# A graph network on one Trainium2 core: a node's own share of the convolution moved from GpSimd to TensorE

**Profile.** The page is one execution under the profiler, slowest core; times in us unless marked ns, Lnnn a source line. Parts: engine busy times, 40 slices in busy tenths (PEclk is TensorE's granted clock), DMA queues, the critical chain, the costliest instruction groups (busy, mean ns, idle before and its releaser), DMA issues.

```text
span 3499.6 us, 45116 instructions
## 1 busy us (share of the span) xinstructions
PE 1775.1 (51%) x9272; PEld 1497.0 (43%) x9273; DVE 1821.3 (52%) x7586; ACT 974.3 (28%) x2606; POOL 2088.5 (60%) x1834
## 2 busy tenths in 40 slices
PE   7403343433345666566666666666666666664000
PEld 2102333333344545455555555555555555553000
DVE  9994222222227999844444444444444444443996
ACT  8980011111124555511111111111111111111333
POOL 0005776443305555377777777777777777777442
PEclk9755666666667777776666666666666777666555
DMA  1392343232214555333333333333333333334785
GB/s 57 140 389 85 121 129 117 99 102 85 99 48 178 192 190 194 140 65 60 60 60 59 58 59 59 60 59 60 60 59 59 60 59 60 59 60 105 277 320 212
DMA packets 224957, 386.25 MB, mean 110 GB/s; under 512 B 35400, under 2 KB 137148, under 8 KB 224908
## 3 DMA queue, kind: packets, MB, share of 16 engines
q0 software_dynamic: 94080, 102.86, 16.6%
q1 hardware_dynamic: 95656, 180.38, 15.2%
q10 hardware_dynamic: 35172, 102.51, 7.4%
HBM read 231.48 MB, written 154.13 MB: 110 GB/s over the span
## 4 chain that ended last, share of the span: by engine, by line
POOL 38%; issue 27%; DVE 19%; PE 6%; DMA 5%; ACT 2%; DVEq 1%; POOLq 0%; ACTq 0%; SPq 0%
POOL osum L473 16%; POOL got_a L459 10%; POOL got_b L459 8%; PE acc L635 5%; POOL dense L488 4%; DVE stats L1293 2%; DMA osum<-total,give 2%; DVE stats L1214 2%; DMA dense<-y_dram,list_i 2%; DVE dense L1001 2%; DVE dense L1246 2%; DVE dense L1206 1%; ACT dense L865 1%; DVE dense L1002 1%; DVE tmp L1169 1%
## 5 line engine op out<-in xcount | busy, mean ns | idle before, releaser
L488 POOL DMA_INDIRECT dense<-y_dram,list_i x392 | 371.3, 947 | 572.7 <-DVE list_i L1103 285.7
L473 POOL DMA_INDIRECT osum<-total,give x392 | 622.0, 1587 | 126.4 <-issue 118.6
L689 PE MATMUL bank<-w_sb,in_t 128*128 128x128 f32 x2352 | 487.3, 398 | 165.3 <-ACT in_t L833 165.3
L689 PEld LDWEIGHTS bank<-w_sb,in_t 128*128 128x128 f32 x2352 | 466.1, 307 | 204.0 <-ACT in_t L833 157.2
L635 PE MATMUL acc<-dense,got_a 128*128 x1568 | 298.8, 377 | 461.3 <-issue 327.6
L635 PEld LDWEIGHTS acc<-dense,got_a 128*128 128x128 f32 x1568 | 288.5, 288 | 472.1 <-issue 472.1
L1119 DVE TENSOR_SCALAR got_a<-iota_h,dense 128x128 f32<-128x128 f16 x784 | 174.2, 294 | 571.5 <-PE acc L635 570.5
L459 POOL DMA_INDIRECT got_a<-x_dram,take_a x392 | 376.7, 961 | 143.1 <-issue 114.6
L459 POOL DMA_INDIRECT got_b<-x_dram,take_b x392 | 372.2, 950 | 119.5 <-issue 119.2
L1274 DVE RECIPROCAL rstd<-dev 128x4 f32<-128x4 f32 x98 | 17.4, 178 | 728.4 <-ACT dev L840 728.4
L673 PE MATMUL bank<-ident,got_a 128*128 128x128 f32 x392 | 140.0, 367 | 469.8 <-DMA got_b<-x_dram,take_b 468.9
(11 more groups left out here) (194 smaller groups left out, 3589.3 us busy)
## 6 DMA issues: line engine op xcount, KB each, us to landing
dense<-in_x SPq DMA_DIRECT2D x96, 512.0 KB, 6.5
osum<-zeros SPq DMA_DIRECT2D x49, 512.0 KB
agg<-dense ACTq DMA_DIRECT2D x98, 256.0 KB, 2.1
ea<-in_edge_attr SPq DMA_DIRECT2D x97, 256.0 KB, 3.0
y_dram<-dense ACTq DMA_DIRECT2D x48, 512.0 KB, 8.4
dense<-agg SPq DMA_DIRECT2D x48, 512.0 KB, 5.3
x_dram<-dense ACTq DMA_DIRECT2D x48, 512.0 KB, 5.5
dense<-x_dram SPq DMA_DIRECT2D x48, 512.0 KB, 5.4
```

The costliest lines, as they stand in the source:

```text
L473: nc.gpsimd.indirect_dma_start(table, bass.IndirectOffsetOnAxis(give[g][:, k:k + 1], 0), total[g][:, k, :], None, bounds_check=None, oob_i ...
L488: nc.gpsimd.indirect_dma_start(ring[:, i % RING * D:(i % RING + 1) * D], None, y_dram, bass.IndirectOffsetOnAxis(list_i[:, i:i + 1], 0), b ...
L689: nc.tensor.matmul(bank[7][:, k, :], in_t[w][:, k, :], w1_sb[:, w, :], start=k == 0 and w == 0, stop=False, skip_group_check=True)
```

**Old kernel.**

| what | before |
|---|---|
| median of three runs | 3503.7 us |
| profiled execution: time, span | 3501.36 us, 3499.6 us |
| busy over the span: PE, DVE, ACT, POOL | 51%, 52%, 28%, 60% |
| W0 products of the dense stage (L657): TensorE instructions, first and last start | 784, 1077.0 and 1472.1 us |
| GpSimd in the dense stage, median: L500, L506 | 1039 ns, 1284 ns, 98 of each |
| ScalarE's copy of a bank of sums out of PSUM (L759), median | 585 ns, 98 of them |

**Computes.**

```python
dinv = rsqrt(1 + in_degree)                       # one number per node
# L0: out[v] = dinv[v] * sum over edges (u->v) of dinv[u]*x[u]  +  dinv[v]^2 * x[v]
conv = (segment_sum(x[src]*dinv[src], dst) * dinv + x * dinv**2) @ W0 + b0
x1   = layernorm(x + relu(conv))
h    = concat(x1[src], x1[dst], edge_attr) @ W1 + b1
x2   = segment_sum(relu(layernorm(h) * gamma + beta), src)
out  = layernorm(x1 + x2)
```

**Modification.** The own share `dinv^2 * xin` is now added on TensorE. ScalarE builds `diag(dinv^2)` for each block from the identity (`own_d`, in place of `scale_d`), and TensorE accumulates `ain^T @ I + xin^T @ diag(dinv^2)` in PSUM, which is the transposed input of the W0 product. The neighbours' sums are scaled by `dinv` as they leave PSUM in the gather stage, by four instructions in place of one copy. GpSimd does nothing in the dense stage. VectorE squares `dinv` once.

```diff
-            def add_d(q, i):                       # GpSimd, the whole function and its loop
-                nc.gpsimd.tensor_tensor(self_in[h][:, :, :], xin[k][:, part, :],
-                                        dinv[:, bass.ds(u * HALF, HALF)].unsqueeze(2).to_broadcast([P, HALF, D]),
-                                        ALU.mult).then_inc(d_self, 1)
-                nc.gpsimd.tensor_tensor(ain[k][:, part, :], ain[k][:, part, :], self_in[h][:, :, :],
-                                        ALU.add).then_inc(d_add, 1)
...
             def turn_d(q, i):
                 k, h, u = q // 2, q % 2, i * 2 * SLOTS + q
-                pe.wait_ge(d_scaled, u + 1)
+                pe.wait_ge(d_own, u + 1)
+                if h == 0:
+                    pe.wait_ge(d_sums[k], i * 16 + 16)
+                    pe.wait_ge(d_x[k], i * 16 + 16)
                 since(pe, d_turned, u - 1)
                 for j in range(HALF):
-                    last = nc.tensor.transpose(bank[h][:, j, :], ain[k][:, h * HALF + j, :], ident[:, :])
+                    nc.tensor.matmul(bank[h][:, j, :], ain[k][:, h * HALF + j, :], ident[:, :], start=j == 0,
+                                     stop=False, skip_group_check=True)
+                    last = nc.tensor.matmul(bank[h][:, j, :], xin[k][:, h * HALF + j, :], own_part[h][:, j, :],
+                                            start=False, stop=True, skip_group_check=True)
                 last.then_inc(d_turn, 1)
...
-                nc.scalar.copy(drop[k][:, :, :], bank[k][:, :, :]).then_inc(m_out, 1)
+                for a in range(HALF):
+                    last = nc.scalar.activation(drop[k][:, a, :], bank[k][:, a, :], ACT.Copy,
+                                                scale=dinv[:, bass.ds(n * HALF + a, 1)])
+                last.then_inc(m_out, 1)
...
-            def scale_d(q, i):
-                k, h, u = q // 2, q % 2, i * 2 * SLOTS + q
-                act.wait_ge(d_add, u + 1)
+            def own_d(q, i):
+                h, u = q % 2, i * 2 * SLOTS + q
+                since(act, d_turn, u - 1)
                 for j in range(HALF):
-                    rows = ain[k][:, h * HALF + j, :]
-                    last = nc.scalar.activation(rows, rows, ACT.Copy, scale=dinv[:, bass.ds(u * HALF + j, 1)])
-                last.then_inc(d_scaled, 1)
+                    last = nc.scalar.activation(own_part[h][:, j, :], ident[:, :], ACT.Copy,
+                                                scale=dinv2[:, bass.ds(u * HALF + j, 1)])
+                last.then_inc(d_own, 1)
...
+            nc.vector.tensor_tensor(dinv2[:, :], dinv[:, :], dinv[:, :], ALU.mult)
...
             def residual(q, i):
-                since(dve, d_self, u + 1)
                 dve.wait_ge(d_prod, u + 1)
```

More of the change, by code:

```diff
@@ L153, in program @@
         root = sb("root", [P, cols])
+        dinv2 = sb("dinv2", [P, cols])
         dense = sb("dense", [P, 3 * SLOTS * ROWS, D])
@@ L173, in program @@
         tile_is = [rows_of(at, steps) for at in (129, 136, 80, 87)]
-        self_in = [sb(f"self_in{h}", [P, HALF, D]) for h in range(2)]
+        own_part = [sb(f"own_part{h}", [P, HALF, P]) for h in range(2)]
         turned = [sb(f"turned{h}", [P, HALF, P]) for h in range(2)]
@@ L243, in program @@
         d_sums, d_x, d_st = sems("d_sums", SLOTS), sems("d_xin", SLOTS), sems("d_st", SLOTS)
-        d_self, d_add, d_scaled, d_turn, d_turned, d_prod, d_pre = (
-            sem(n) for n in ("d_self", "d_add", "d_scaled", "d_turn", "d_turned", "d_prod", "d_pre"))
+        d_own, d_turn, d_turned, d_prod, d_pre = (
+            sem(n) for n in ("d_own", "d_turn", "d_turned", "d_prod", "d_pre"))
         d_step, d_stat, d_dev, d_rstd, d_shift, d_x1, d_x1_act = (
@@ L491, in _ @@
                     bounds_check=None, oob_is_err=True).then_inc(m_got[i % LANDING], 16)
-            def add_d(q, i):
-                k, h, u = q // 2, q % 2, i * 2 * SLOTS + q
[L496 to L499, removed]
-                nc.gpsimd.tensor_tensor(self_in[h][:, :, :], xin[k][:, part, :],
-                                        dinv[:, bass.ds(u * HALF, HALF)].unsqueeze(2).to_broadcast([P, HALF, D]),
-                                        ALU.mult).then_inc(d_self, 1)
-                if h == 0:
-                    pool.wait_ge(d_sums[k], i * 16 + 16)
-                pool.wait_ge(d_self, u + 1)
-                nc.gpsimd.tensor_tensor(ain[k][:, part, :], ain[k][:, part, :], self_in[h][:, :, :],
-                                        ALU.add).then_inc(d_add, 1)
-            over(pool, units, 2 * SLOTS, (0, add_d))
             for k in range(SLOTS):
@@ L822, in store_d @@
                     act.dma_start(node_rows(x1_dram, c), dout[k][0:held(c), :, :]).then_inc(d_st[k], 16)
-            over(act, units, 2 * SLOTS, (3, scale_d), (2, turned_d), (-1, normal_act(0)), (-2, normal_act(1)),
+            over(act, units, 2 * SLOTS, (3, own_d), (2, turned_d), (-1, normal_act(0)), (-2, normal_act(1)),
                  (0, dev_d), (-3, store_d))
```

**Forecast.** The prediction took VectorE, partly waiting for GpSimd, as the dense stage's bound before and TensorE after: 97 units of 3.56 us, 345 in place of 395 us, 50 less, against some 6 us lost, giving 3460 us, range 3438 to 3495.

**Effect.** Change in run time: -2.4%.

The changed kernel takes 3419.26 us (median of 4 runs, 3418.14 to 3423.16) beside 3503.92 us for the kernel before (4 runs, 3503.26 to 3505.69): a ratio of 0.976, with a 95% interval of 0.9743 to 0.9777, or 84.7 us less. The profiled execution took 3418.76 us with a span of 3417.0 us.

What follows compares the result with a forecast made beforehand.

Steps and rivals of the forecast that it cites:

- VectorE's long instructions are waits for GpSimd: Dense stage before the change: an 8-column addition lasting 1.25 us was read as VectorE held until GpSimd's operation ends.
- it falls to about 5 us per chunk: Dense stage: with GpSimd taken out, VectorE should fall from 8.1 to about 5 us per chunk.
- TensorE becomes the bound: Dense stage: a unit's four transposes become eight f32 products, sixteen instructions, so TensorE sets the pace at 7.1 us per chunk.
- the clock rises to its upper level: Dense stage: TensorE hardly pauses, so its clock should hold near 2.4 GHz.
- The slow case: Dense stage: TensorE granted 1.2 GHz mostly, 6.1 us per unit, stage 592 us, time about 3700 us; slower by over 0.2%: 0.10.
- the size of TensorE's work for one unit: Dense stage: 2.14 us for sixteen new instructions, 1.07 for eight, about 0.35 for the bias, 3.56 us in all.
- a dense stage 50 us shorter: 97 units of 3.56 us are 345 us in place of 395, and the edge stage starts that much earlier.
- allowance of 6 us for scaled evictions and pauses: Some 6 us lost together to scaled evictions in the gather stage, mostly hidden, and TensorE's waits between units.

**Why the time fell by 85 us and not by 44.**

The main cause is that VectorE is no longer held up by GpSimd. Before, VectorE was the bound of the dense stage with about 8.2 us per chunk of 1024 nodes in mid-stage, of which about 3.3 us were waiting behind GpSimd's four operations: with those cut short, the same chunk took 4.9 us. When GpSimd's two operations per unit were put back into the changed kernel, on constants and with nobody waiting for their results, it took 3505.4 us beside 3507.5 us for the kernel before: the gain of 84.7 us was gone in full.

- The forecast that VectorE's long instructions are waits for GpSimd, and that it falls to about 5 us per chunk, was right. With GpSimd's operations cut to 8 of 128 columns in the old kernel, a chunk took 4.9 us and the program 3354.5 us, although each step of the chain was still there. The Trainium skill ("SBUF — State Buffer", section "Who interferes with whom") says that the port pair shared by VectorE and GpSimd is an exclusive lock, and that a VectorE instruction with two inputs in SBUF contends with a GpSimd instruction that reads SBUF. The traces agree: an addition of 8 columns, both inputs in SBUF, lasted 1.24 us beside a GpSimd operation of 1.30 us, and 0.17 us alone. In the changed kernel VectorE was busy 38.75 of 50 us, 4.9 us per chunk of 6.4.
- The forecast that TensorE becomes the bound was right: it is busy 50.00 of 50 us in mid-stage, and with the product of `xin` and the diagonal matrix left out of the changed kernel, it took 3358.4 us in place of 3419.3.
- The forecast that the clock rises to its upper level was right: granted 1.00, 2.4 GHz, from 1080 to 1350 us, with TensorE busy without a pause, where it was 0.74 before with TensorE busy 32.90 of 50 us. The slow case, at 1.2 GHz and 3700 us, did not arise; its sum took 1.85 us for eight instructions where the row that it names lists 1.91, but to the start of the bias that group took 1104.87 - 1103.03 = 1.84 us.
- The step that failed is the size of TensorE's work for one unit, which is half a chunk. The forecast of 3460 us was a dense stage 50 us shorter and 6 us lost elsewhere. For a unit it took 3.56 us: 1.07 us for eight instructions, read from one group of the kernel before, twice that for the sixteen new ones, and 0.35 us for the bias. Measured are 0.98 + 1.89 + 0.32 = 3.19 us. Over 97 units the difference of 0.37 us is 36 us of the 41 us by which the forecast of 3460 us was too high. Two things were wrong in it. First, the group that was read is of the slower of two kinds (PEld is the weight load):

```profile
1106.93 0.97 PEld L657 LDWEIGHTS acc<-w_sb,turned 128*128 128x128 f32 x8
...
1258.94 0.97 PEld L657 LDWEIGHTS acc<-w_sb,turned 128*128 128x128 f32 x8
1259.04 1.06 PE L657 MATMUL acc<-w_sb,turned 128*128 128x128 f32 x8
1260.03 0.38 PE L659 MATMUL acc<-bias_row,ones_row 3*128 3x512 bf16 x1
```

These are groups of the kernel before. In the one that the forecast read, the first weight load began 0.02 us before the first product (1106.95 us), and the group took 1.07 us to the start of its bias; in the other it began 0.10 us before, and the group took 1260.03 - 1259.04 = 0.99 us. The changed kernel shows both kinds side by side, 0.99 us in an unbroken stream and 1.09 us for its last group:

```profile
1385.03 0.97 PEld L646 LDWEIGHTS acc<-w_sb,turned 128*128 128x128 f32 x8
1385.14 1.06 PE L646 MATMUL acc<-w_sb,turned 128*128 128x128 f32 x8
...
1386.13 0.39 PE L648 MATMUL acc<-bias_row,ones_row 3*128 3x512 bf16 x1
1386.44 0.97 PEld L646 LDWEIGHTS acc<-w_sb,turned 128*128 128x128 f32 x8 [0.23 <-issue]
1386.45 1.16 PE L646 MATMUL acc<-w_sb,turned 128*128 128x128 f32 x8
...
1387.54 0.38 PE L648 MATMUL acc<-bias_row,ones_row 3*128 3x512 bf16 x1
```

Second, the sixteen new instructions were counted as two such groups, and they run as one: fourteen of them take 1202.68 - 1201.11 = 1.57 us, 0.11 us each. Of the 0.37 us, 0.25 lie in the sixteen, 0.09 in the W0 product and 0.03 in the bias. What makes a weight load late was not tried.

- The other 5 us are the allowance of 6 us for scaled evictions and pauses, of which 86.0 - 84.7 = 1.3 us were used: the stage between the first and the last W0 product got 86.0 us shorter and the program 84.7. The gather stage ended 3.0 us later; by the trace the scaled evictions, 1.14 us in place of 0.59, make most of that, but they were not tried apart. Against that, TensorE's first instruction of the dense stage came 1.3 us earlier (1072.57 in place of 1073.86 us), since it no longer waits for GpSimd and ScalarE. In mid-stage there are no pauses.

The last load of `x` takes 18 to 20 us in both kernels. Before, VectorE stood idle for 7.8 us behind it; after, TensorE waited 0.5 us. That is part of the same 86 us, and was not tried apart.

**What to carry to other kernels.**

An engine that is 99% busy may be waiting for a large part of that time, here about 3.3 of 8.2 us: compare the shortest and the mean duration of one instruction shape, and if they lie far apart, look at what another engine runs in the same microseconds. Work taken off such an engine's neighbour can be worth much without one instruction less on the engine itself (153 us with GpSimd's operations cut short in the old kernel), but the next bound decides: here TensorE gave back some 60 us of what VectorE had gained. Size a stage that an engine will fill from its back-to-back rate, taken from several groups, and not from one group of a stage with pauses: 0.99 us stood in the same trace as 1.07.

**What the runs showed of the hardware.**

- VectorE's operations differ in whether GpSimd holds them. Normalising (two per-row scalars) and adding two SBUF operands were stretched to 0.93 to 1.30 us beside a GpSimd operation. The residual, which reads one operand from PSUM, was not. In the kernel before, one that began 0.12 us after GpSimd's addition, and ran beside it all through, took 0.68 us:

```profile
1090.17 1.32 POOL L506 TENSOR_TENSOR dense<-dense,self_in 128x512 f32<-128x512 f32 x1
1090.29 0.68 DVE L1206 SCALAR_TENSOR_TENSOR dense<-acc,dense 128x512 f32<-128x512 f32 x1
```

With GpSimd's operations cut short, all 98 residuals took 676 to 693 ns, so 0.68 us is what one takes unhindered. Whether the operand in PSUM is the reason was not tried.

- Taking work off GpSimd also raised TensorE's clock in the old kernel, where TensorE's own instructions stayed the same: it was granted 1.00 when TensorE waited for ScalarE at most 0.8 us at a time, and 0.74 when it waited up to 3.9 us. So the unchanged W0 product sped up from a median of 417 to 275 ns per instruction.
